# Roots on VectorE, a new order of the first FFN steps, and expert outputs in tile pairs

## The edit

The two inverse roots of the layer norm and the RMS norm of quads 1 to 3 are made on VectorE, with a guess on the bits and three Newton rounds on both roots at once, in place of four GpSimd operations for each quad. Around the first FFN steps the lists of all four engines are laid anew: two u transposes and one input product stand ahead of the first z transpose, v of two sequences ahead of the first z scale, some statistics later, and VectorE's third and fourth gate products are interleaved with the placing of the first quad. In the expert stage the products with s and the additions of x take two tiles in one instruction, and the last five of 46 pairs are multiplied on VectorE instead of GpSimd; the stores stay one for each tile.

```diff
+TILE_PAIRS = (SLOT_TILES + 1) // 2
+POOL_GATED = TILE_PAIRS - 5
...
-        minus_mean, var_eps, var_rms = sb("minus_mean", [P, TILES]), sb("var_eps", [P, TILES]), sb("var_rms", [P, TILES])
-        a_all, rstd = sb("a_all", [P, TILES]), sb("rstd", [P, TILES])
-        t1, t2, newton = sb("t1", [P, QT]), sb("t2", [P, QT]), sb("newton", [P, QT])
+        minus_mean, variances, roots = sb("minus_mean", [P, TILES]), sb("variances", [P, 2, TILES]), sb("roots", [P, 2, TILES])
+        var_rms, var_eps = variances[:, 0], variances[:, 1]
+        a_all, rstd = roots[:, 0], roots[:, 1]
+        t1, t2, newton = sb("t1", [P, QT]), sb("t2", [P, QT]), sb("newton", [P, 2 * QT])
...
-        def silu_of(t):
-            return rows[:, 2 * RING + t % RING, 2 * D:3 * D]
-
-        def gated_of(t):
-            return bias_of(t)
-
-        def both_of(p):
-            at = 2 * RING + 2 * p % RING
-            tiles = slice(at, at + len(pair_tiles(p)))
-            return rows[:, tiles, D:2 * D], rows[:, tiles, 2 * D:3 * D]
+        def pair_rows(p, ring):
+            at = ring * RING + 2 * p % RING
+            return rows[:, at:at + len(pair_tiles(p)), :]
+
+        def sums_of(p):
+            return pair_rows(p, 0)[:, :, S0:S0 + D]
+
+        def x_of(p):
+            return pair_rows(p, 0)[:, :, X0:X0 + D]
+
+        def outs_of(p):
+            return pair_rows(p, 1)[:, :, 2 * D:3 * D]
+
+        def gated_of(p):
+            return pair_rows(p, 2)[:, :, 0:D]
+
+        def moes_of(p):
+            return pair_rows(p, 2)[:, :, D:2 * D]
+
+        def silus_of(p):
+            return pair_rows(p, 2)[:, :, 2 * D:3 * D]
...
             def norm_scales(k):
                 of = tiles_of(k)
-                pool.wait_ge(rstd_done, k + 1)
+                if k:
+                    pool.wait_ge(roots_step, ROOT_STEPS * k)
+                else:
+                    pool.wait_ge(rstd_done, 1)
...
             norm_scales(0)
             for g in range(4):
                 v_tiles(g)
-            a_pow(1)
-            rstd_pow(1)
             norm_scales(1)
-            row_ends(0)
+            for g in range(4, 6):
+                v_tiles(g)
             for g in range(2):
                 z_scale_factor(g, 1, g)
                 z_scale(g)
+            row_ends(0)
             for i in range(B):
                 quad = i // 2 + 1
                 even = i % 2 == 0 and quad < QUADS
                 odd = i % 2 == 1 and quad < QUADS
-                if even:
+                if even and i:
                     for g in range(4 * quad, 4 * quad + 2):
                         v_tiles(g)
+                if i == 2:
+                    norm_scales(3)
                 if i + 2 < POOL_ZS:
                     z_scale_factor(i + 2, 1, i + 2)
                     z_scale(i + 2)
...
                     for g in range(4 * quad + 2, 4 * quad + 4):
                         v_tiles(g)
                 if i == 0:
-                    a_pow(2)
-                    rstd_pow(2)
                     norm_scales(2)
-                if i == 1:
-                    a_pow(3)
-                    rstd_pow(3)
-                    norm_scales(3)
                 if odd:
                     row_ends(quad)
                 for g in SCATTERS.get(i, ()):
...
             for g in range(ON_TIME, B):
                 scatter_sums(g)
 
-            def gated(t):
-                pool.wait_ge(sums_loaded[t % RING], 16 * (t // RING + 2))
-                pool.wait_ge(silu_done, t // 2 + 1)
-                nc.gpsimd.tensor_tensor(gated_of(t), row_of(t)[:, S0:S0 + D], silu_of(t), ALU.mult).then_inc(gated_done, 1)
+            def gated(p):
+                for t in pair_tiles(p):
+                    pool.wait_ge(sums_loaded[t % RING], 16 * (t // RING + 2))
+                pool.wait_ge(silu_done, p + 1)
+                nc.gpsimd.tensor_tensor(gated_of(p), sums_of(p), silus_of(p), ALU.mult).then_inc(gated_done, 1)
 
             def store(t):
-                pool.wait_ge(out_done, t + 1)
+                pool.wait_ge(out_done, t // 2 + 1)
                 nc.gpsimd.indirect_dma_start(
                     out_rows, bass.IndirectOffsetOnAxis(ap=row_of(t)[:, TOKEN:TOKEN + 1].bitcast(U32), axis=0),
                     out_of(t), None, bounds_check=B * T - 1, oob_is_err=False).then_inc(stored[t % RING], 16)
...
-            for t in range(SLOT_TILES + 4):
-                if t < SLOT_TILES:
-                    gated(t)
-                for u in range(SLOT_TILES):
-                    if t == u + (4 if u < LONG_LAG else 1):
-                        store(u)
+            for p in range(TILE_PAIRS + 2):
+                if p < POOL_GATED:
+                    gated(p)
+                for of in range(TILE_PAIRS):
+                    if p == of + (2 if of < LONG_LAG // 2 else 1):
+                        for t in pair_tiles(of):
+                            store(t)
...
             def u_tiles(g):
-                act.wait_ge(shift_done, g // 4 + 1)
+                if g >= 4:
+                    act.wait_ge(shift_dve, g // 4)
+                else:
...
-            gap_to_tanh(0)
+            u_tiles(4)
+            u_tiles(5)
             square(0)
             square(1)
+            gap_to_tanh(0)
+            u_T_copy(4)
             z_high(0)
-            u_tiles(4)
-            u_tiles(5)
+            u_T_copy(5)
+            in_copy(4)
+            u_tiles(6)
             z_high(1)
-            u_tiles(6)
-            u_tiles(7)
             for i in range(B):
                 quad = i // 2 + 1
                 even = i % 2 == 0 and quad < QUADS
                 odd = i % 2 == 1 and quad < QUADS
                 silu(3 * i)
+                if i == 0:
+                    u_tiles(7)
                 silu(3 * i + 1)
-                if even:
+                if even and i:
                     u_T_copy(4 * quad)
                     u_T_copy(4 * quad + 1)
                     in_copy(4 * quad)
...
+            def norm_roots(k):
+                of, done = tiles_of(k), ROOT_STEPS * (k - 1)
+                dve.wait_ge(var_done, k + 1)
+                root_guess(roots[:, :, of], variances[:, :, of], roots_step)
+                for r in range(ROOT_ROUNDS):
+                    root_round(roots[:, :, of], variances[:, :, of], newton[:].rearrange("p (i t) -> p i t", i=2), roots_step,
+                               done + 1 + 3 * r)
+                dve.wait_ge(roots_step, done + ROOT_STEPS)
+                nc.vector.tensor_tensor(shift[:, of], minus_mean[:, of], a_all[:, of], ALU.mult).then_inc(shift_dve, 1)
...
             route(1)
+            norm_factors(1)
+            norm_roots(1)
             scan(0)
-            norm_factors(1)
             route(2)
             residual(0, 0)
+            residual(0, 1)
             route(3)
-            residual(0, 1)
-            route_gap(0)
             residual(0, 2)
             residual(0, 3)
+            route_gap(0)
             route_hot(0)
             stats(8)
             stats(9)
             stats(10)
+            z_low(0)
             stats(11)
             norm_factors(2)
-            z_low(0)
-            stats(12)
-            stats(13)
+            route(4)
+            norm_roots(2)
             z_low(1)
-            stats(14)
-            stats(15)
             for i in range(B):
                 quad = i // 2 + 1
                 even = i % 2 == 0 and quad < QUADS
                 odd = i % 2 == 1 and quad < QUADS
                 last = i % 2 == 0 and 2 <= i <= 2 * (QUADS - 1)
+                if odd and i > 1:
+                    scan(quad)
+                if i != 1:
+                    gate_value(3 * i)
                 if odd:
                     route_hot(quad)
-                    scan(quad)
-                gate_value(3 * i)
                 if last:
                     residual(quad - 1, 3)
                 if i == 0:
+                    stats(12)
                     rank_rows(0)
                     page_counting(0)
                 if i == 6 or i == 9:
...
                 gate_value(3 * i + 1)
                 if i == 6 or i == 9:
                     late_z_round(i // 9, 0)
+                if i == 2:
+                    stats(15)
+                    norm_factors(3)
+                    norm_roots(3)
                 if last:
                     places(quad - 1)
                     if quad < QUADS:
                         next_pages(quad - 1)
-                if even:
+                if even and i:
                     route(4 * quad)
                 if i >= 1 and i + 1 < B:
                     z_low(i + 1)
...
                 if i:
                     second_residual(i - 1)
                 if i == 0:
+                    gate_value(2)
                     places(0)
+                    scan(1)
                     next_pages(0)
+                    gate_value(3)
                 if even:
                     route(4 * quad + 1)
+                if i == 1:
```

(57 more changed lines are left out.)

## The program it belongs to

```python
x = L0_attn_x                                  # [16, 512, 128] float32
xn = layernorm(x)                              # eps 1e-5
# s: a recurrent block and an FFN on xn
u = rmsnorm(xn, ssm_norm_w)                    # eps 1e-6
Bu = einsum('btd,nd->btn', u, B_w)             # 32 states
h_t = sigmoid(log_lambda) * h_(t-1) + Bu_t     # scan over 512 steps
x1 = xn + einsum('btn,dn->btd', h, C_w) + D_skip * u
z = rmsnorm(x1, ffn_norm_w)
s = x1 + (silu(z @ w1.T) * (z @ w3.T)) @ w2.T  # 344 hidden
# g: two of eight experts for each token of xn, weights renormalized
scores = top-2 softmax of xn @ Wg
g = silu(sum_e scores_e * (relu(xn @ W1_e + b1_e) @ W2_e + b2_e))   # 256 hidden
out = x + s * g
```

## Where the time went without the edit

| | before |
|---|---|
| time, median of 3 | 409.13 us |
| profiled execution: its own time / span of the trace | 410.14 / 408.4 us |
| TensorE matmul (PE) busy | 354.3 us, 87% |
| GpSimd (POOL) busy | 304.6 us, 75% |
| VectorE (DVE) busy | 286.2 us, 70% |
| ScalarE (ACT) busy | 235.1 us, 58% |
| chain that ended last | PE 53%, POOL 21%, issue 10%, DVE 7% |

### Its profile

How to read it: one execution, slowest core, us unless ns; L and a number is a source line. 1 busy time by engine, 2 the same in 40 slices (tenths; PEclk the granted TensorE clock), 3 DMA queues, 4 the chain that set the end, 5 groups by cost and what they waited for, 6 DMA issues and landing times.

```text
span 408.4 us, 9441 instructions
## 1 busy us (share of the span) xinstructions
PE 354.3 (87%) x2604; PEld 323.0 (79%) x2604; DVE 286.2 (70%) x1022; ACT 235.1 (58%) x679; POOL 304.6 (75%) x402
## 2 busy tenths in 40 slices
PE   0584796998998999999999999999999999999900
PEld 0571685787786878889889999999999999999900
DVE  4749579789776885864535776758888878878810
ACT  1532751863766246333337787777787787787600
POOL 3879749598889777787775577678878787787880
PEclk9999598999999999999999999999999999999965
DMA  7889999960230334453473455547645544542000
GB/s 194 219 233 327 349 350 362 356 189 22 98 121 0 113 144 159 157 191 141 152 229 115 107 133 143 141 106 191 163 133 139 160 133 122 130 115 70 3 0 0
DMA packets 59019, 63.38 MB, mean 155 GB/s; under 512 B 7698, under 2 KB 53998, under 8 KB 58967
## 3 DMA queue, kind: packets, MB, share of 16 engines
q1 hardware_dynamic: 50088, 44.76, 38.5%
q0 software_dynamic: 7392, 17.80, 12.0%
q10 hardware_dynamic: 1488, 0.22, 0.3%
HBM read 26.79 MB, written 37.71 MB: 158 GB/s over the span
## 4 chain that ended last, share of the span: by engine, by line
PE 53%; POOL 21%; issue 10%; DVE 7%; DMA 3%; SPq 1%; ACT 1%; POOLq 0%; DVEq 0%; ACTq 0%
PE hid L1263 17%; PE ffn L1275 9%; PE state L1275 9%; POOL slots L404 7%; PE ffn L1168 4%; POOL out_dram L477 2%; PE hid L1081 2%; POOL rows L353 2%; PE hid L1082 2%; PE hid L1083 2%; DMA gate<-in_L_attn_w_dram 1%; POOL a_all L329 1%; POOL rstd L336 1%; POOL rz L379 1%; PE inp L1253 1%
## 5 line engine op out<-in xcount | busy, mean ns | idle before, releaser
L477 POOL DMA_INDIRECT out_dram<-rows x91 | 92.5, 1016 | 32.3 <-issue 20.4
L1263 PE MATMUL hid<-x_T,W_pair 128*128 128x128 f32 x728 | 96.0, 275 | 0.0
L1263 PEld LDWEIGHTS hid<-x_T,W_pair 128*128 128x128 f32 x728 | 88.4, 192 | 0.0
L404 POOL DMA_INDIRECT slots<-rows,place_i x52 | 53.1, 1021 | 16.1 <-issue 15.3
L644 ACT ACTIVATE W_pair<-W_all 128x256 f32 x182 | 64.8, 408 | 0.0
L660 ACT ACTIVATE hid_T<-hid 128x512 f32<-128x512 f32 x91 | 54.3, 597 | 15.9 <-PE hid L1263 15.9
L556 ACT ACTIVATE gate<-hid 128x512 f32<-128x512 f32 (+1 forms) x48 | 28.1, 593 | 47.7 <-PE hid L1083 47.6
L473 POOL TENSOR_TENSOR rows<-rows 128x128 f32<-128x128 f32 x91 | 43.0, 473 | 10.2 <-ACT rows L664 4.3
L1275 PE MATMUL state<-W_all,hid_T 128*128 x368 | 48.8, 276 | 0.0
L1275 PE MATMUL ffn<-W_all,hid_T 128*128 x360 | 47.7, 275 | 0.6 <-DVE rows L1048 0.6
L1168 PE MATMUL ffn<-w2T,gate 128*128 128x128 f32 x372 | 47.7, 279 | 0.0
(11 more groups left out here) (192 smaller groups left out, 710.9 us busy)
## 6 DMA issues: line engine op xcount, KB each, us to landing
slots<-pad_row SPq DMA_DIRECT2D x7, 2535.0 KB, 24.2
rows<-slots SPq DMA_DIRECT2D x91, 130.0 KB, 2.3
rows<-slots SPq DMA_DIRECT2D x91, 65.0 KB, 2.2
rows<-in_L_attn_x_dram SPq DMA_DIRECT2D x16, 256.0 KB, 6.7
out_dram<-rows POOLq DMA_INDIRECT x91, 2.8
W_all<-in_L_ffn_W_dram SPq DMA_DIRECT2D x2, 512.0 KB, 7.8
W_row<-in_L_ffn_W_dram SPq DMA_DIRECT2D x2, 512.0 KB, 11.5
slots<-rows,place_i POOLq DMA_INDIRECT x64, 2.8
```

The costliest lines, as they stand in the source:

```text
L404: nc.gpsimd.indirect_dma_start(slots.ap(), bass.IndirectOffsetOnAxis(ap=place_i[:, t:t + 1], axis=0), rows[:, t, :], None).then_inc(scatte ...
L477: nc.gpsimd.indirect_dma_start(out_rows, bass.IndirectOffsetOnAxis(ap=row_of(t)[:, TOKEN:TOKEN + 1].bitcast(U32), axis=0), out_of(t), None ...
L1263: made = pe.matmul(wide[t % 4][:, c * P:(c + 1) * P], W[:, c * P:(c + 1) * P], x_T[:, t % 4, :], start=True, stop=True)
```

## Expected

The prediction took TensorE to set the pace from about 42 us on, leaving only its holes, low starting clock and tail to gain. 409.1 less 7.5 at the start and 4.5 in the tail gave about 397 us, range 392 to 402.5.

## On the chip

Faster: a run takes 1.1% less time than it did.

The changed kernel takes 404.72 us (median of 20 runs) beside 409.69 us for the kernel before, also 20 runs: 5 us less. The ratio is 0.9888, with a 95% interval of 0.9873 to 0.9902. That is faster, as forecast, but by 5 us where 12 were forecast, and outside the range of 392 to 402.5 us. The twenty runs spread with the granted clock: 402.95 to 405.13 us at a mean of 0.970 or 0.971 of full speed, 404.58 to 407.32 us at 0.965 to 0.967, and one run of 409.49 us at 0.960, which the ratio leaves out. The profiled execution took 404.39 us with a span of 402.7 us, 5.7 us less than the span before.

A forecast was written before the change was run, and what follows sets the result against it.

The forecast's parts named there:

- the front: Start and first FFN steps: sooner first z, gate product ahead of the placing, higher clock, less VectorE's new work; together 7.5 us.
- the first z: Start: with the second quad's roots off GpSimd, the first z should come some 3 us sooner, shortening TensorE's 6.38 us hole.
- from about 42 us on TensorE sets the pace: FFN steps and expert tiles: TensorE busy almost without a break, so only its holes, low starting clock and tail can pay.
- The roots: VectorE before the scan: ten short operations and a product, 2.5 us with waits, fit into its 4.28 us wait.
- The tail: Behind TensorE's last matmul: with the last five pairs gated on VectorE only GpSimd's stores remain, gaining 4.5 us.
- pairing changes nothing between the front and the tail: Between start and tail: pairing gains nothing, since TensorE is full.
- hole of 3.51 us ahead of the gate product: First FFN step: VectorE's gate product, for which TensorE waits, now stands ahead of the placing, gaining 2.5 us.
- the clock from 40 to 50 us: TensorE at half clock, 6.70 us busy: a shorter hole before it gives back 1.5 of some 3.3 us.
- The slower outcome that was feared: VectorE's first three steps stretched 6 us or more, 46 pairs stalled 0.2 us each: about 412 us; chance of slower 0.04.

## Afterwards

### Why the direction was right and the size wrong

**The main cause of the gain.** Four of the 5 us come from the new expert stage: products with s and additions by pairs, and the last five products on VectorE. The kernel before with that stage alone took 405.8 us beside 409.8. Two things make it. GpSimd's backlog behind TensorE's last matmul shrinks, from 10.06 to 7.60 us; and TensorE's way through the stage is 1.25 us shorter, nearly all of it a hole near 275 us in which it waited for a sum that VectorE had behind an addition waiting for GpSimd. The front alone, roots and new order, took 408.6 us beside 409.5.

**Where the front's gain went.** The forecast was that the front would bring 7.5 us, and TensorE does reach that lead: its first state product of the second quad starts 7.86 us sooner. That the figures are close is in part luck, since the first z, counted 3 us sooner, came 1 us later: the lead is 0.84 us at the first rank products and 6.21 behind the hole ahead of the gate product. Then TensorE waits 4.26 us for VectorE's residual, which it did not before; the products behind the wait run at a lower clock (0.72 of full speed from 70 to 80 us, 0.98 before), its rank products taking 3.36 us instead of 2.29; and at the quad's fourth residual the lead is 0.21 us. From that residual to the last FFN products it is 123.1 us in the changed kernel and 124.5 in the kernel before. These 1.4 us answer to TensorE's wait of 1.59 us for the third quad's scan, which is gone; they are what the front keeps. Whether it is the later quads' roots leaving GpSimd that removed this wait was not run by itself.

**The step that failed: "from about 42 us on TensorE sets the pace".** The forecast counted every hole closed in TensorE's work as time gained. But up to about 80 us VectorE's list sets the pace: the chain that ended last in the changed kernel runs on VectorE from 52.3 to 70.8 us, on TensorE, behind its wait and at the lower clock, to 76.5, and on VectorE again. The trace before hinted at it: from 60 to 70 us VectorE was busy 9.66 of the 10 us, TensorE 6.49; GpSimd was as full (9.76), but in the changed kernel it is not (1.89), and VectorE still is (9.69). The order of the list let TensorE run ahead and then wait. Moving the awaited residual up, ahead of two routings, did not help: TensorE then waited 4.13 us for another operation of the same list, the quad's fourth residual started at 80.74 us, and the kernel took 407.1 us. What helped was to shorten what the list takes: with the large GpSimd operations moved away from VectorE's short ones in two places (ahead of the scan, and in the placing of the first quad's rows and the page operations behind it), that residual came at 77.03 us, the last FFN products 4 us sooner than in the changed kernel (about 1.1 us of that from earlier inputs in that execution), and the kernel took 402.0 us, with an interval clear of the changed kernel's. TensorE's wait in the second step was still 3.25 us there.

**The roots were mis-sized.** Forecast were 2.5 us that fit into a wait of 4.28 us ahead of the scan. The chain by itself was sized well: with GpSimd's operations moved away it ran from 25.04 to 27.46 us, 2.42 us. But it was priced from operations that ran alone, and the factors ahead of it (the sums and variances, 24.35 us on) move there too: beside GpSimd's v four operations took 1.06, 1.25, 0.90 and 1.24 us instead of 0.17 to 0.18, about 3.7 us of stretch. The trace before had the price: one operation of 0.19 us (L838, at 86.15 us) took 1.22 us at 62.97 us beside GpSimd's. The scan started at 31.49 us instead of 28.57 and the first z came 1 us later, not 3 sooner. With v of two sequences made later the stretch was gone, the scan was back at 28.31 us, and the last FFN products started 2 us sooner than in the changed kernel (0.4 of it from earlier inputs); that kernel took 402.7 us. Even so its first z transpose, at 40.73 us, was only 1.15 us ahead of the old 41.88, as the first residual now waited 2.47 us for the v put off. No run shows the roots with neither the stretch nor that wait.

The Trainium skill, page "SBUF — State Buffer", section "Who interferes with whom", says that the pair of ports that VectorE shares with GpSimd is an exclusive lock, and that a VectorE instruction in a two-port mode contends for it: whichever issues first gets the pair for the whole instruction, and the other is blocked. The trace agrees with such a lock, though it shows times and not ports: the four stretched operations ahead of the scan started behind GpSimd's and ended within 0.04 us of them, and the stretch moved along when GpSimd's operations were moved.

**The tail was over-sized.** Forecast were 4.5 us; it was 2.5. Gating the last pairs on VectorE did take that work from GpSimd. But the last store but four waits 1.42 us for an addition of a pair that VectorE's list has behind a later tile's sums. It starts 1.46 us after TensorE's last matmul, and it and the four stores behind it take 6.14 us. The forecast that pairing changes nothing between the front and the tail was wrong by 1.25 us, to the good.

**What was right.** The hole of 3.51 us ahead of the gate product went, and the clock from 40 to 50 us rose from 0.50 to 0.83. The slower outcome that was feared, by stalls of pairs in the expert stage, did not come: TensorE runs through the expert stage without a wait.

### What to carry to other kernels

Closing a hole in the busiest engine is worth only what the engine that feeds it has to spare behind it: read the windows of both engines for the next steps, and look for an operation from which on the remaining time is constant over variants, because an edit ahead of it counts by how far it moves that operation. When work moves onto an engine, price it with the engine beside it running; the same operation is in the trace both ways. The one reordering of the full list tried here only moved the wait; making the list shorter brought time, and made the wait shorter.

### What the runs showed that was not expected

- A VectorE operation of 0.17 us over 128x16 took up to 1.30 us beside a GpSimd operation over 128x512, ending with it. Operations that read one input from PSUM, where the matmuls' results lie, did not stretch beside the same ones: a residual that started 0.07 us behind GpSimd's took 0.69 us, the scan 1.22 us, both as elsewhere.
- When GpSimd's work is moved, the stretch can turn up in other VectorE operations: put behind the placing, GpSimd's work lengthened three page operations to 1.13, 1.01 and 1.22 us; put beside the routings, it found one cast and made it 1.28 us.
- Behind TensorE's wait in the second step (2.10 to 4.75 us) its 16 rank products took 3.10 to 3.92 us in the eight kernels with the new front, instead of 2.29 in the kernel before, where it does not wait there; so such a hole cost 0.8 to 1.6 us more than its length. The granted clock from 70 to 80 us was 0.70 to 0.90 in these, 0.98 before.
